# Layer norm of input 2 beside heads 10 to 14 of the first attending phase, in place of heads 2 to 8

**Trace summary.** The page is one execution under the profiler, slowest core; times in us unless marked ns, Lnnn a source line. Parts: engine busy times, 40 slices in busy tenths (PEclk is TensorE's granted clock), DMA queues, the critical chain, the costliest instruction groups (busy, mean ns, idle before and its releaser), DMA issues. The chain is left out here.

```text
span 1819.9 us, 40067 instructions
## 1 busy us (share of the span) xinstructions
PE 1767.2 (97%) x13200; PEld 1083.5 (60%) x13200; DVE 1377.6 (76%) x2973; ACT 998.8 (55%) x2022; POOL 371.0 (20%) x612
## 2 busy tenths in 40 slices
PE   8997999999999999999999999999999999999998
PEld 3444556555555555546654445878888887874443
DVE  6887887868778787788857555777777777777996
ACT  5535766157670666618844333666666666663332
POOL 0000000000000000001100771322323232325760
PEclk9998999999999999999999999999999999999999
DMA  9942433233331343415628885788888888867883
GB/s 364 398 159 44 105 59 59 55 84 59 62 68 35 85 73 58 99 54 109 116 79 199 298 285 200 261 297 303 287 296 291 296 285 295 300 207 271 294 276 117
DMA packets 277260, 331.35 MB, mean 182 GB/s; under 512 B 194216, under 2 KB 195752, under 8 KB 270000
## 3 DMA queue, kind: packets, MB, share of 16 engines
q1 hardware_dynamic: 253104, 189.66, 37.0%
q0 software_dynamic: 24064, 140.52, 21.6%
HBM read 216.87 MB, written 67.13 MB: 156 GB/s over the span
## 5 line engine op out<-in xcount | busy, mean ns | idle before, releaser
L475 POOL TENSOR_SCALAR erec<-erec 128x1 f32<-128x1 f32 x256 | 48.7, 190 | 850.8 <-DVE erec L970 849.3
L1968 DVE SCALAR_TENSOR_TENSOR wp<-raw,wp 128x2816 f16<-128x2816 f32 (+1 forms) x90 | 199.7, 2219 | 23.2 <-ACT wp L1770 23.2
L668 ACT ACTIVATE probs<-probs,nmx 128x512 f32<-128x512 f32 (+3 forms) x256 | 141.0, 552 | 78.3 <-DVE nmx L986 78.2
L2237 PE MATMUL fb<-tiles,wp 128*128 128x256 f16 (+1 forms) x1728 | 169.6, 255 | 0.0
L1770 ACT ACTIVATE wp<-raw 128x2816 f16<-128x2816 f32 (+1 forms) x90 | 165.6, 1840 | 6.3 <-DMA raw<-in_w13s 6.3
L2253 PE MATMUL fb<-wp,rhp 128*128 128x512 f16 (+3 forms) x864 | 163.9, 343 | 0.0
L2237 PEld LDWEIGHTS fb<-tiles,wp 128*128 128x128 f16 x1728 | 144.7, 98 | 16.1
L1973 DVE SCALAR_TENSOR_TENSOR wp<-raw,wp 128x1536 f16<-128x1536 f32 (+1 forms) x92 | 114.6, 1245 | 48.6 <-ACT wp L1775 48.5
L1829 ACT ACTIVATE rhp<-rhf 128x256 f16<-128x256 f32 (+1 forms) x144 | 54.8, 381 | 174.8 <-DVE rhf L2044 174.8
L896 DVE SCALAR_TENSOR_TENSOR small<-rl,iw,small 128x128 f32<-128x128 f32 x240 | 124.8, 546 | 14.9 <-ACT rl L605 14.9
L1093 PE MATMUL pair<-kiT,qiT 128*128 128x128 f16 (+3 forms) x624 | 108.0, 298 | 18.8 <-ACT rl L605 12.9
(11 more groups left out here) (333 smaller groups left out, 3586.5 us busy)
## 6 DMA issues: line engine op xcount, KB each, us to landing
raw<-in_w13s SPq DMA_DIRECT2D x42, 512.0 KB, 5.7
sorted_scratch<-zrow SPq DMA_DIRECT2D x20, 1024.0 KB, 13.5
tiles<-sorted_scratch SPq DMA_DIRECT2D x32, 512.0 KB, 4.8
expert_scratch<-later SPq DMA_DIRECT2D x32, 512.0 KB, 3.6
raw<-in_w2s SPq DMA_DIRECT2D x44, 256.0 KB, 3.4
xt<-in_x SPq DMA_DIRECT2D x20, 256.0 KB, 5.6
oT<-in_wqi SPq DMA_DIRECT2D x4, 1024.0 KB, 7.8
wo<-in_wmod SPq DMA_DIRECT2D x4, 1024.0 KB, 12.9
```

The costliest lines, as they stand in the source:

```text
L668: act.activation(probs[:, span(t)], probs[:, span(t)], ACT.Exp, scale=-1.0, bias=nmx[:, t:t + 1], accum_out=esum[:, t:t + 1]).then_inc(s[" ...
L1968: dve.scalar_tensor_tensor(out=wp13[:, slot, LO, 0:width], in0=raw13[:, slot, 0:width], scalar=SW, in1=wp13[:, slot, HI, 0:width], op0=ALU ...
L2237: ins = pe.matmul(HB[u][ct][0:m, g, 0:w], wp13[:, u, a, a0:a0 + m], xT[:, u, c * KT + k, 0:w], start=(n == 0), stop=(n == 11))
```

**Old kernel.**

| what | value |
|---|---|
| median of 3 runs | 1820.79 us |
| profiled execution, time and span | 1821.71 us, 1819.9 us |
| TensorE busy | 1767.2 us (97%) |
| VectorE busy | 1377.6 us (76%) |
| ScalarE busy | 998.8 us (55%) |
| first operation of head 1 and of head 15 in phase 1 on VectorE | 153.17 us, 306.39 us |
| first operation of the top-k after phase 1 | 324.59 us |

**Reference program.**

```python
# x: (4, 512, 512); 16 heads of 128; top 64 keys chosen by an indexer
h = layernorm(x) * (1 + ca) + sa
qi, ki, iw = hadamard(h @ wq_idx), hadamard(h @ wk_idx), h @ w_iw
I  = einsum('bth,bhts->bts', iw, relu(einsum('bthd,bsd->bhts', qi, ki)))
idx = top_k(causal(I), 64)                       # per token
q, k, v = h @ wq, h @ wk, h @ wv                 # k and v shared by the heads
p  = softmax(q . k[idx] * hd ** -0.5)
x  = x + ga * ((p . v[idx]) @ wo)
h  = layernorm(x) * (1 + cb) + sb
x  = x + gb * moe(h)                             # shared expert + top 4 of 16
```

**Modification.** The two `ln_stats` steps move from heads 2 and 4 to heads 10 and 11, `ln_sd` from head 5 to head 12, the two `ln_norm` steps from heads 6 and 8 to heads 13 and 14. Heads 0 to 14 are unrolled instead of 0 to 11, on all engines that run `some_first`; the loop keeps head 15. Phases 2 and 3 stay as they are.

```diff
         def some_first(eng, body, ph, after=None):
 
-            first = 12 if ph == 1 else 7
+            first = 15 if ph == 1 else 7
             for h in range(first):
                 body(h)
...
-                    if at(h, 5 if ph == 1 else 4):
+                    if at(h, 12 if ph == 1 else 4):
                         ln_sd(ph + 1)
...
                 def beside(h, ph=ph):
-                    stats, norm = ((2, 4), (6, 8)) if ph == 1 else ((2, 3), (5, 6))
+                    stats, norm = ((10, 11), (13, 14)) if ph == 1 else ((2, 3), (5, 6))
                     if at(h, *stats):
                         for t in (2 * stats.index(h), 2 * stats.index(h) + 1):
                             ln_stats(ph + 1, t)
```

**Predicted.** The prediction took VectorE to set the pace of heads with extra work in the first attending phase. Its terms, 3.24 - 0.44 + 0.22 - 0.48 = +2.5 us on 1820.8 us, gave 1823.3 us, range 1821.5 to 1825.0.

**Outcome.** The edit hardly moved the run time (+0.22%).

Measured beside each other, the changed kernel takes 1825.99 us (median of 9 runs, 1824.26 to 1828.26) and the kernel before 1822.31 us (median of 9, 1820.2 to 1823.12). The ratio is 1.0022, 95% interval 1.0014 to 1.0031: slower by about 3.7 us. Over its 9 runs the kernel before also has a median 1.5 us above the 1820.79 us of the first three.

What follows compares the result with a forecast made beforehand.

Steps and rivals of the forecast that it cites:

- The stats in heads 10 and 11: Heads 10 and 11 already hold gates and leave VectorE no idle, so two stats of 1.62 us add +3.24 us.
- What the delay does to TensorE: From q's low half to the next head's first operation, an unrolled head was taken to need 5.98 us.
- Emptying heads 2 to 8: Heads 2 and 4 give back about 0.22 us each on VectorE, heads 6 and 8 nothing; -0.44 us in the sum.
- Heads 12 to 14: Unrolling saves 0.16 us each, -0.48 us; normalising costs about 0.11 us in 13 and 14; ScalarE has room for square roots.
- What follows the phase takes nothing back: Top-k on VectorE, then phase 2, start later by the +2.5 us sum, and nothing there recovers it.
- The forecast's way to a plain loss: Unrolling saves nothing, normalisings cost 1.00 us each, square roots delay q's high half some 0.6 us: about 1826.6 us.

Runs made afterwards that it cites:

- the second execution: The changed kernel run again with no edit, profiled a second time; 1826.95 us (11 runs), ratio 1.0021 to the kernel before.

**Why the prediction was wrong.**

The main cause of the loss is that the layer norm's stats were put on the two heads that already had a gate on VectorE, the engine that sets the pace there. Stats of two tiles take 1.62 us, and head 10 or 11 became 1.62 to 1.65 us longer wherever TensorE's clock held (13.03 to 13.06 us in place of 11.41 us). These two heads make 3.3 us of the loss; a fall of TensorE's clock behind one of them makes another 1.3 us; what the change saves elsewhere is 0.9 us. With the gates alone moved to heads 6 and 8 the phase (VectorE's first operation of head 1 to that of head 15) of the changed kernel fell from 156.93 to 152.71 us, and the kernel took 1821.41 us against 1822.33 us before, ratio 0.9996 (0.9987 to 1.0005).

- **The stats in heads 10 and 11, forecast +3.24 us on VectorE: right.** Measured 1.62 and 1.64 us.
- **What the delay does to TensorE: the step that failed.** The forecast took the way from q's low half to the next head as the fixed 5.98 us of an unrolled head. In one of the two heads it was 7.30 us. Stats and gate together hold the scores back until TensorE has been idle for 2.3 us, where it was 0.69 us before, and behind one of the two gaps the granted clock went to the lower of its two levels (0.60 on average over 4 us, 0.57 in the second execution): three matmuls took 1.46 us in place of 0.82 us, and the head lost 1.3 us more. It was head 10 in one profiled execution and head 11 in the other (14.34 and 14.40 us). With eight extra matmuls in each gap, and VectorE's work untouched, the clock held, both heads lasted 13.0 us, and the phase stood at +2.39 us; with four at +2.43 us. That is one execution of each, four gaps without a fall. This is the forecast sum but for 0.1 us. The Trainium skill, page "TensorE: Matmul & The Clock Gate", section "Part 1: The HAM clock gate (the "warmup" mystery)", says that the monitor's window runs freely and isn't reset when a kernel starts, so that the same kernel meets it in another place each time; the traces fit this, with the same two gaps and the fall behind the first in one execution and the second in the other.
- **Emptying heads 2 to 8, forecast -0.44 us: right in kind, a little large.** Heads 2 and 4 gave 0.18 and 0.17 us, since q's low half then waits for ScalarE's weight conversion; heads 6 and 8 gave at most 0.01 us.
- **Heads 12 to 14, forecast -0.48 + 0.22 us: the forecast gain was too small.** The three heads are 0.25, 0.13 and 0.14 us shorter, 0.52 us in all. The normalising costs nothing, not 0.11 us each: with heads 12 to 14 unrolled and the layer norm left in its old place, VectorE waits 0.93 to 1.01 us before q's low half, where the forecast used the 0.89 us of a looped head.
- **What follows the phase takes nothing back: right.** The delay of 3.5 us at the start of the top-k is still 3.6 us at the end of the last top-k, at 800 us.
- **The forecast's way to a plain loss, 1826.6 us, lies near the measured time by luck.** It had unrolled heads that save nothing (they save 0.52 us), normalisings at their full 1.00 us (they cost nothing) and square roots that delay q (head 12 takes 10.35 us with them and without them). It had no term for the clock.

The sum of the measured terms is 1.62 + 1.64 + 1.31 - 0.35 - 0.52 = 3.70 us (the 1.31 us being head 10's 2.93 us less 1.62 us), against 3.71 us in the trace. That the medians also differ by 3.7 us proves less than it seems: the two traced executions differ by 6.6 us in all, since the changed kernel's was the slowest of its runs and met a second fall of the clock near 962 us. The forecast change was +2.5 us. The forecast time, 1823.3 us with a top of 1825.0 us, missed 1825.99 us by two things of about equal size: this fall of the clock, and a starting point of 1820.79 us that nine runs put at 1822.31 us. Either alone would have left the time inside the range. The outcome, slower by over 0.2%, had been given a chance of 0.12.

What stays open: the median times do not show that preventing the fall helps. The kernels with eight and with four extra matmuls took 1827.72 and 1826.43 us, the changed kernel 1826.95 us. Part of this is the clock elsewhere. With eight, a fall near 908 us, which the changed kernel also had in one of its two executions, took back 1.2 us, and another 2.1 us were lost towards the end at full clock, for a cause that was not found. With four, nothing was lost behind the phase in the traced execution. The fastest runs speak for a gain with four matmuls (2.2 us above the fastest of the kernel before, where the changed kernel's are 4.1 and 4.5 us above) and not with eight (4.3 us above).

**What to carry to other kernels.**

Work moved beside a step costs what is left of it after that step's own idle time on the engine that sets the pace: the same stats cost 0.2 us in a head whose VectorE waits for a weight conversion and 1.6 us in a head that already has a gate. Before moving work, list what each target step already carries, and look for steps with idle time in front of the hand-over. Then ask what the delay does to TensorE: if its wait grows from tenths of a microsecond to more than two, a fall of the granted clock is a term of its own in the sum, here 1.3 us at one of two gaps.

**What the runs showed of the hardware.**

- A TensorE idle time of 2.25 to 2.34 us, between stretches in which it was busy, was followed by a fall of the granted clock in two of the four gaps of that size that were traced; four gaps of 0.58 to 1.48 us in the same places had none.
- The fall is not bound to one gap of the program. Behind a 2.0 us wait that all kernels have near 905 us the clock held in the kernel before and in the first execution of the changed one, and fell to 0.66 over 5 us in the second:

```profile
910.00:915.00 5.00, 5.00 (x31) 0.66 0.64 148
```

- A fall does not need a long wait. Before the one that brought the changed kernel to 0.69 in 960 to 965 us, TensorE was busy for 4.99 of 5.00 us, mostly with matmuls of 17 columns. Three of the seven traces have a fall at this place, and the kernel before, with the same matmuls, has none:

```profile
956.74 3.49 PE L89 MATMUL mid<-small,wide 128*128 128x17 f16 x132
```

- Single runs of the kernel before spread from 1820.73 to 1825.56 us, more than the whole effect, and the spread goes with the mean granted clock of the run: the 5 runs at 0.996 took 1821.3 us on average, the 21 at 0.995 took 1822.3 us, the 6 at 0.994 took 1824.7 us and the one at 0.993 took 1824.3 us. The lengths of heads with the same work agreed to 0.02 us between the traces, but for heads with or just behind a fall of the clock. A change of a few microseconds is located by the trace, while the medians only bound it.
- Taking three heads out of the loop saved 0.25 us for the first and 0.13 and 0.14 us for the others.
